# Token list of a mixture-of-experts decoder layer: one-hots built for eight units at a time, codes multiplied into the row side

## The edit

Units are handled in 32 groups of G = 8. The column numbers are laid out eight times, [P, HI, 8], and the low parts, high parts and codes of both choices are copied to bf16 tensors [P, NT, 2]. For each group one `tensor_tensor` compares 128 x 8 elements (`by_row`) and one 256 x 8 elements (`block_of`), the eight values of the group being broadcast along the columns. The code is now multiplied into the row side (`coded`): in three of four groups by ScalarE, eight activations `Copy` with a scale for each partition, each reading and writing every eighth element of the tile; in one of four by VectorE in one `tensor_tensor`. TensorE does the same 256 matmuls; both operands are now read with a step of eight elements (16 bytes). Buffers hold four groups, and semaphores count groups.

```diff
--- before.py
+++ after.py
@@ -1307,28 +1307,29 @@
 
     NT, CAP = D["T"] // P, D["CAP"]
     HI = NE * CAP // P
-    R, RA = 6, 2
-    U = 2 * NT
-    SHARE = 6
+    U, G, R = 2 * NT, 8, 4
+    N = U // G
     BIAS = 127 - NT // 2
+    ON_DVE = [k for k in range(N) if k % 4 == 3]
+    ON_ACT = [k for k in range(N) if k % 4 != 3]
     with ExitStack() as ctx:
         sb, ps, sem = allocators(nc, ctx, "disp_")
-        column, columns = sb("column", [P, HI], I32), sb("columns", [P, HI], BF16)
+        column, columns = sb("column", [P, HI, G], I32), sb("columns", [P, HI, G], BF16)
         place, power = sb("place", [P, NT], I32), sb("power", [P, NT], I32)
-        row1, unit = sb("row1", [P, 1]), sb("unit", [P, 1])
-        code, code_minus = sb("code", [P, NT]), sb("code_minus", [P, NT])
-        low_minus, high_minus = [[sb(f"{n}{i}", [P, NT]) for i in range(2)] for n in ("low_minus", "high_minus")]
-        by_row, block_of = ([sb(f"{n}{k}", [P, m], BF16) for k in range(R)] for n, m in (("by_row", P), ("block_of", HI)))
-        row_gap, block_gap = ([sb(f"{n}{k}", [P, m]) for k in range(RA)] for n, m in (("row_gap", P), ("block_gap", HI)))
-        row_a, block_a = ([sb(f"{n}{k}", [P, m], BF16) for k in range(RA)] for n, m in (("row_a", P), ("block_a", HI)))
+        row1, code = sb("row1", [P, 1]), sb("code", [P, NT])
+        low, high, code_of = (sb(n, [P, NT, 2], BF16) for n in ("low", "high", "code_of"))
+        by_row = [sb(f"by_row{k}", [P, P, G], BF16) for k in range(R)]
+        coded = [sb(f"coded{k}", [P, P, G], BF16) for k in range(R)]
+        block_of = [sb(f"block_of{k}", [P, HI, G], BF16) for k in range(R)]
         codes, number, nothing = sb("codes", [P, HI]), sb("number", [P, HI]), sb("nothing", [P, HI])
         upper = sb("upper", [P, HI], I32)
         code_sum = ps("code_sum", [P, HI])
-        numbered, link, built, spaced, shaped, summed, tail_out = (
-            sem(n) for n in ("numbered", "link", "built", "spaced", "shaped", "summed", "tail_out"))
-        ON_ACT = [u for u in range(U) if u % SHARE == SHARE - 1]
-        ON_DVE = [u for u in range(U) if u % SHARE != SHARE - 1]
+        numbered, link, rows_built, built, coded_dve, coded_act, summed, tail_out = (
+            sem(n) for n in ("numbered", "link", "rows_built", "built", "coded_dve", "coded_act", "summed", "tail_out"))
         powers = power[:, :].bitcast(F32)
+
+        def of_group(t, k, n):
+            return t[:, :, :].rearrange("p n i -> p (n i)")[:, G * k:G * k + G].unsqueeze(1).broadcast_to([P, n, G])
 
         with nc.Block() as block:
             @block.sync
@@ -1339,7 +1340,7 @@
 
             @block.gpsimd
             def _(pool):
-                nc.gpsimd.iota(column[:, :], [[1, HI]], base=0, channel_multiplier=0).then_inc(numbered, 1)
+                nc.gpsimd.iota(column[:, :, :], [[1, HI], [0, G]], base=0, channel_multiplier=0).then_inc(numbered, 1)
                 pool.wait_ge(numbered, 1)
 
             @block.vector
@@ -1352,21 +1353,22 @@
                 chain.step(v.tensor_copy(row1[:, :], C["number"][:, 0:1]))
                 chain.step(v.tensor_scalar(row1[:, :], row1[:, :], 1.0 / P, 1.0, ALU.mult, ALU.add))
                 chain.step(v.tensor_scalar(code[:, :], powers, row1[:, :], None, ALU.mult))
-                chain.step(v.tensor_scalar(code_minus[:, :], code[:, :], -1.0, None, ALU.mult))
-                chain.step(v.memset(unit[:, :], 1.0))
                 for i in range(2):
-                    chain.step(v.tensor_scalar(low_minus[i][:, :], C["low"][i][:, :], -1.0, None, ALU.mult))
-                    chain.step(v.tensor_scalar(high_minus[i][:, :], C["high"][i][:, :], -1.0, None, ALU.mult))
+                    chain.step(v.tensor_copy(low[:, :, i], C["low"][i][:, :]))
+                    chain.step(v.tensor_copy(high[:, :, i], C["high"][i][:, :]))
+                    chain.step(v.tensor_copy(code_of[:, :, i], code[:, :]))
                 dve.wait_ge(numbered, 1)
-                chain.step(v.tensor_copy(columns[:, :], column[:, :]))
-                for d, u in enumerate(ON_DVE):
-                    n, i, k = u // 2, u % 2, d % R
-                    if d >= R:
-                        dve.wait_ge(summed, ON_DVE[d - R] + 1)
-                    v.tensor_scalar(by_row[k][:, :], columns[:, 0:P], C["low"][i][:, n:n + 1], None, ALU.is_equal)
-                    v.tensor_scalar(block_of[k][:, :], columns[:, :], C["high"][i][:, n:n + 1], code[:, n:n + 1],
-                                    ALU.is_equal, ALU.mult).then_inc(built, 1)
-                dve.wait_ge(summed, U)
+                chain.step(v.tensor_copy(columns[:, :, :].rearrange("p h g -> p (h g)"), column[:, :, :].rearrange("p h g -> p (h g)")))
+                for k in range(N):
+                    if k >= R:
+                        dve.wait_ge(summed, k - R + 1)
+                    v.tensor_tensor(by_row[k % R][:, :, :], columns[:, 0:P, :], of_group(low, k, P), ALU.is_equal).then_inc(rows_built, 1)
+                    v.tensor_tensor(block_of[k % R][:, :, :], columns[:, :, :], of_group(high, k, HI), ALU.is_equal).then_inc(built, 1)
+                    if k in ON_DVE:
+                        dve.wait_ge(rows_built, k + 1)
+                        v.tensor_tensor(coded[k % R][:, :, :], by_row[k % R][:, :, :], of_group(code_of, k, P), ALU.mult)\
+                            .then_inc(coded_dve, 1)
+                dve.wait_ge(summed, N)
                 chain.step(v.tensor_copy(codes[:, :], code_sum[:, :]))
                 chain.step(v.tensor_scalar(upper[:, :], codes[:, :].bitcast(I32), 16, None, ALU.logical_shift_right))
                 chain.step(v.tensor_copy(number[:, :], upper[:, :]))
@@ -1377,38 +1379,27 @@
 
             @block.scalar
             def _(act):
-                def gaps(a):
-                    n, i, k = ON_ACT[a] // 2, ON_ACT[a] % 2, a % RA
-                    need(act, shaped, a - RA + 1)
-                    nc.scalar.activation(row_gap[k][:, :], columns[:, 0:P], ACT.Abs, bias=low_minus[i][:, n:n + 1])
-                    nc.scalar.activation(block_gap[k][:, :], columns[:, :], ACT.Abs, bias=high_minus[i][:, n:n + 1])\
-                        .then_inc(spaced, 1)
-
-                act.wait_ge(link, 13)
-                gaps(0)
-                for a, u in enumerate(ON_ACT):
-                    n, k = u // 2, a % RA
-                    if a + 1 < len(ON_ACT):
-                        gaps(a + 1)
-                    act.wait_ge(spaced, a + 1)
-                    if a >= RA:
-                        act.wait_ge(summed, ON_ACT[a - RA] + 1)
-                    nc.scalar.activation(row_a[k][:, :], row_gap[k][:, :], ACT.Relu, bias=unit[:, :], scale=-1.0)
-                    nc.scalar.activation(block_a[k][:, :], block_gap[k][:, :], ACT.Relu, bias=code[:, n:n + 1],
-                                         scale=code_minus[:, n:n + 1]).then_inc(shaped, 1)
+                for k in ON_ACT:
+                    act.wait_ge(rows_built, k + 1)
+                    if k >= R:
+                        act.wait_ge(summed, k - R + 1)
+                    for u in range(G):
+                        n = (G * k + u) // 2
+                        last = nc.scalar.activation(coded[k % R][:, :, u], by_row[k % R][:, :, u], ACT.Copy, scale=code[:, n:n + 1])
+                    last.then_inc(coded_act, 1)
 
             @block.tensor
             def _(pe):
-                for u in range(U):
-                    if u in ON_ACT:
-                        a = ON_ACT.index(u)
-                        pe.wait_ge(shaped, a + 1)
-                        row, blocks = row_a[a % RA], block_a[a % RA]
+                for k in range(N):
+                    pe.wait_ge(built, k + 1)
+                    if k in ON_DVE:
+                        pe.wait_ge(coded_dve, ON_DVE.index(k) + 1)
                     else:
-                        d = ON_DVE.index(u)
-                        pe.wait_ge(built, d + 1)
-                        row, blocks = by_row[d % R], block_of[d % R]
-                    nc.tensor.matmul(code_sum[:, :], row[:, :], blocks[:, :], start=u == 0, stop=u == U - 1).then_inc(summed, 1)
+                        pe.wait_ge(coded_act, ON_ACT.index(k) + 1)
+                    for u in range(G):
+                        last = nc.tensor.matmul(code_sum[:, :], coded[k % R][:, :, u], block_of[k % R][:, :, u],
+                                                start=k + u == 0, stop=k == N - 1 and u == G - 1)
+                    last.then_inc(summed, 1)
```

## What the kernel has to compute

```python
loc1 = jnp.cumsum(m1, axis=0) - 1.0
loc2 = jnp.cumsum(m2, axis=0) - 1.0 + m1.sum(0, keepdims=True)
m1 = m1 * (loc1 < C)
m2 = m2 * (loc2 < C)
...
buf = jnp.zeros((N_EXPERTS, C, D), x.dtype)
buf = buf.at[top1, s1].set(x, mode='drop')
buf = buf.at[top2, s2].set(x, mode='drop')
h = jax.nn.relu(jnp.einsum('ecd,edf->ecf', buf, w1) + b1[:, None, :])
```

## Baseline

| | before |
|---|---|
| median of 3 executions | 5761.31 us (5759.67 to 5765.2) |
| profiled execution, its own time | 5762.09 us |
| span of the profile | 5760.4 us |
| busy: PE, PEld, DVE, ACT, POOL | 93%, 73%, 73%, 60%, 35% |
| first build of a unit to last matmul's end, `dispatch` | 3907.7 to 3998.0 us |
| granted TensorE clock in that stretch | 0.50 |

### Profiler output for the unedited kernel

The page is one execution under the profiler, slowest core; times in us unless marked ns, Lnnn a source line. Parts: engine busy times, 40 slices in busy tenths (PEclk is TensorE's granted clock), DMA queues, the critical chain, the costliest instruction groups (busy, mean ns, idle before and its releaser), DMA issues. The chain is left out here.

```text
span 5760.4 us, 147941 instructions
## 1 busy us (share of the span) xinstructions
PE 5380.1 (93%) x44315; PEld 4184.1 (73%) x44316; DVE 4199.9 (73%) x11654; ACT 3449.5 (60%) x7739; POOL 2039.4 (35%) x1753
## 2 busy tenths in 40 slices
PE   0899999979999999799999999976999999999998
PEld 0677777757777777577777777742888888888887
DVE  7898999867777777688888888878555555555554
ACT  4788888758888888567677676745323222323222
POOL 0322222223343334244444444420333343333433
PEclk9999999989999999999999999985999999999999
DMA  5777777746666666466666666633222222222221
GB/s 155 178 185 184 182 184 184 180 126 182 182 185 184 186 184 184 117 181 173 176 180 169 180 173 176 180 87 44 37 55 54 37 52 56 33 47 56 41 39 24
DMA packets 631701, 750.54 MB, mean 130 GB/s; under 512 B 143364, under 2 KB 560333, under 8 KB 631473
## 3 DMA queue, kind: packets, MB, share of 16 engines
q1 hardware_dynamic: 575136, 679.62, 45.1%
q0 software_dynamic: 49152, 63.10, 6.9%
q10 hardware_dynamic: 7184, 5.00, 0.4%
HBM read 476.49 MB, written 272.24 MB: 130 GB/s over the span
## 5 line engine op out<-in xcount | busy, mean ns | idle before, releaser
L1537 PE MATMUL exp_res<-exp_w,exp_hT 128*128 128x256 f32 x4096 | 925.9, 379 | 0.0
L1537 PEld LDWEIGHTS exp_res<-exp_w,exp_hT 128*128 128x128 f32 x4096 | 769.2, 190 | 98.5
L1730 POOL DMA_INDIRECT out_dram<-exp_gated,exp_token x256 | 406.1, 1586 | 993.9 <-DVE exp_gated L1704 373.7
L831 ACT ACTIVATE F_probs<-F_scoreT 128x512 f32<-128x512 f32 x1024 | 585.8, 592 | 233.6 <-PE F_scoreT L658 233.3
L940 DVE TENSOR_REDUCE F_tops<-F_score 128x2 f32<-128x512 f32 x1024 | 684.4, 687 | 52.9 <-PE F_score L686 36.0
L940 DVE TENSOR_REDUCE A_tops<-A_score 128x3 f32<-128x384 f32 x1024 | 528.4, 554 | 62.2 <-PE A_score L676 54.2
L1593 ACT ACTIVATE exp_lone<-exp_lead 128x256 f32<-128x256 f32 x256 | 98.2, 384 | 770.8 <-PE exp_lead L1547 752.4
L831 ACT ACTIVATE A_probs<-A_scoreT 128x384 f32<-128x384 f32 x1024 | 451.1, 488 | 28.5 <-PE A_scoreT L646 15.1
L1587 ACT ACTIVATE exp_hT<-exp_hT,exp_b 128x512 f32<-128x512 f32 x512 | 339.3, 712 | 92.6 <-DVE exp_hT L1673 92.6
L658 PE MATMUL F_scoreT<-QS,KS 98*128 98x256 bf16 x2048 | 365.4, 275 | 9.7 <-ACT F_probs L831 1.5
L686 PE MATMUL F_score<-KS,QS 96*128 96x256 bf16 x2048 | 362.8, 274 | 8.6 <-DMA KS<-d_k 7.6
(11 more groups left out here) (366 smaller groups left out, 14061.9 us busy)
## 6 DMA issues: line engine op xcount, KB each, us to landing
QS<-d_q SPq DMA_DIRECT2D x384, 192.0 KB, 3.7
KS<-d_k SPq DMA_DIRECT2D x256, 192.0 KB, 4.0
QS<-d_q SPq DMA_DIRECT2D x384, 128.0 KB, 3.8
KS<-d_k SPq DMA_DIRECT2D x256, 128.0 KB, 4.0
d_q<-A_q_parts SPq DMA_DIRECT2D x64, 384.0 KB, 3.6
d_k<-A_k_parts SPq DMA_DIRECT2D x64, 384.0 KB, 3.9
QS<-d_q SPq DMA_DIRECT2D x384, 64.0 KB, 3.6
d_q<-X_q_parts SPq DMA_DIRECT2D x64, 384.0 KB, 2.7
```

Of the source, the lines that this page charges most:

```text
L831: nc.scalar.activation(probs[m % 2][0:KR, at:at + HB, :].rearrange("p u x -> p (u x)"), scoreT[i % TB][0:KR, 0:HB * TCOL], ACT.Exp)\
L1537: last = mm(res[t][:, s, :], hT[par][:, f, (2 * t + s) * P:(2 * t + s + 1) * P], w2[k][:, f, :], start=begin and f == fs[0], stop=f == BY_ ...
L1730: nc.gpsimd.indirect_dma_start(out, bass.IndirectOffsetOnAxis(token[j % (2 * XB)][:, s:s + 1], 0), gated[par][:, s, :], None, bounds_check ...
```

## Forecast, written ahead of the run

VectorE was taken to bound the old 90 us stage; in the new one all three engines come near 60 us. With filling 4, cast 2 and step 3 that made 69 us, 21 less: 5740 us, range 5727 to 5764.

## Measured

Slower: a run takes 0.66% more time than it did.

The changed kernel takes 5799.75 us (median of 6 executions, 5798.43 to 5801.26; before: 5758.77 to 5765.2) against 5760.53 us for the kernel before (6 executions as well): 39.2 us or 0.66% slower, ratio 1.0066 with a 95% interval of 1.0055 to 1.0076. The profiled execution has a span of 5798.0 us against 5760.4.

A forecast was written before the change was run, and what follows sets the result against it.

The forecast's parts named there:

- VectorE bounds the old stage: From first build to last matmul, 90.3 us: VectorE builds 214 units without a gap, one each 0.42 us; TensorE mostly waits.
- The bf16 comparisons run at half of the f32 price: VectorE's all-bf16 two-input operations: half of f32's 1.04 ns an element, 0.06 us beside each; 1.7 us for a group's two comparisons.
- VectorE has 60 us of work: VectorE in the changed stage: 32 x 1.7 us for comparisons plus 8 x 0.6 us for products of codes, 60 us.
- ScalarE has 60 us: ScalarE in the changed stage: 192 activations of 128 columns, near 0.31 us from start to start, so 60 us.
- TensorE at most 59 us: TensorE in the changed stage: 0.23 us a unit at clock 0.50 when nothing holds it, so at most 59 us.
- The step may cost a little: The step of 16 bytes in what ScalarE and TensorE read or write: a possible small cost, 3 us.
- Filling adds 4 us: Filling and draining groups in the changed stage: 4 us added.
- the larger cast 2 us: The column cast, 2048 columns now, before 256 in 0.29 us: 2 us added.
- The strongest other way: Comparisons at f32's 1.04 ns an element: VectorE needs 114 us, time about 5787 us; slower outcomes in all had 0.17.
- TensorE at double cost: TensorE paying double for the 16-byte step, said to do much the same, about 5787 us; slower in all 0.17.
- the same 9 us beside it: Additions to the stage beside the engines' work: filling and draining 4 us, column cast 2 us, 16-byte step 3 us.
- the forecast stage of 69 us: The stretch from first build to last matmul: 69 us in sum instead of 90, 21 us less.

## Afterwards

### Why the prediction was wrong

The main cause of the 39 us: in the changed layout the elements that TensorE and ScalarE take lie 16 bytes apart, and at that step each element costs both engines about double (TensorE: at the clock of 0.50 that it had here). TensorE needs 0.46 us a unit where packed operands took 0.21 us at the same clock of 0.50 ((1.86 - 0.42) / 7 in a burst of eight), so 256 units take 117.5 us. ScalarE needs 0.57 us an activation where packed ones took 0.29 us. With both engines on packed pieces and nothing else changed the stage lasted 62.8 us; as changed it lasts 125.2 us, and it was 90.3 us before.

Point by point, by what the prediction said:

- *VectorE bounds the old stage, one unit each 0.42 us.* Right: VectorE had no idle time there over the 90.3 us.
- *The bf16 comparisons run at half of the f32 price; VectorE has 60 us of work.* Right. Comparisons of 1024 and 2048 elements take 692 and 1219 ns, 0.51 ns an element more, and the stage with packed operands, bound by VectorE, took 62.8 us. The Trainium skill, page "VectorE: DVE Perf Modes", section "What auto-detection actually checks", says that a two-input operation gets the doubled rate if every tensor is 16-bit with a step of 1 or -1. The traces agree: with one value repeated along the innermost dimension the same comparisons took 1215 and 2281 ns.
- *ScalarE has 60 us, TensorE at most 59 us.* Right for packed operands alone: 192 activations at 0.29 us are 56 us, and with TensorE alone on packed operands its 256 matmuls were busy for 50.5 us (part of them at a clock above 0.50). Both prices had been read from rows with packed operands and were put on operands with a step of 16 bytes.
- *The step may cost a little: 3 us.* This is the step that failed. It costs 62.4 us (125.2 less 62.8). It was sized without any row with such a step, and as an addition beside three engines that all stood at 60 us, where any doubling of one engine sets the stage.
- *Filling adds 4 us, the larger cast 2 us.* Filling was near right, a little high: 62.8 us for the packed stage, 60 us of it VectorE's. The cast's term was twice too large. The start of the stage grew by 3.5 us: 0.94 us is the cast, 2.35 us is the first `tensor_scalar` (2.75 us, before 0.40), which ends with GpSimd's longer iota (2.69 us, before 0.35). That term was not foreseen.
- *The strongest other way was VectorE at the f32 price, 114 us, or TensorE at double cost, near 5787 us.* Its own terms add up to more: 114 us and the same 9 us beside it are 123 us of stage, near 5794 us. The second half is what happened; all slower outcomes together had a chance of 0.17, and it named TensorE alone. ScalarE doubles too. With TensorE alone on packed operands the stage still took 113.9 us, with ScalarE alone 120.8 us. So a repair of one of the two would have left the kernel slower than before.

In sum the time came from the stage, 34.9 us, and its start, 3.5 us: together 38.4 us in the profiled executions, whose spans differ by 37.6 us. The medians differ by 39.2 us.

The Trainium skill, page "Advanced Engine Details and Errata", section "Memory Cachelines", says that SBUF has lines of 16 bytes and that at least two accesses must fall in a line to hide its latency. ScalarE's traces agree: at a step of 16 bytes an activation took 0.57 us, at 8 bytes 0.30 us, packed 0.29 us. TensorE's agree at clock 0.50 (0.46, 0.23 and 0.21 us a matmul of 256 columns). At clock 1.00 they do not: with 8 bytes, two elements to a line, it still took 0.23 us where packed operands took 0.11 us, and the measurement decides. The Trainium skill's page "SBUF — State Buffer", in the note on cachelines under "Door 1", puts a step of 8 bf16 elements among the free ones; here that very step, 16 bytes, doubled both engines' cost, and here too the measurement decides.

With groups of four units, a step of 8 bytes, the same design was 20.8 us faster than the kernel before it (ratio 0.9962, 0.9948 to 0.9976): a gain of the size predicted for the eight (21 us less) could be had without the 16-byte step. That the two sizes agree so well is partly chance: the forecast stage of 69 us held 3 us for the step and 60 us of VectorE, where the four-unit stage, 67.8 us, held some 67 us of VectorE.

### What to carry to other kernels

A price read from a row holds for that row's access pattern too: when a change makes one engine's operands fit by giving another engine a step, look for a row with that step before the sum, and where there is none, let a doubled price stand as a case of its own on every engine that reads or writes the tensor. In a stage in which several engines come out at the same load, a price that doubles on any one of them sets the end; here either of two was enough. Interleaving bf16 data for VectorE's sake paid four wide (two elements in 16 bytes: stage 67.8 us), and not eight wide (125.2) or with each one-hot packed (118.0). Even four wide it paid because VectorE set the pace: 256 matmuls at the measured 0.23 us are 59 us (an estimate), and at clock 1.00 packed operands would need half of that.

### What the runs showed of the hardware

- TensorE's price went away when the moving operand was packed. With only the stationary operand at a step of 16 bytes the median record of a weight load grew from 98 to 144 ns (mostly at a clock of 1.00; at 0.50 packed loads have 147 ns too, in the run with eight packed one-hots), and the stage took 63.4 instead of 62.8 us.
- From one matmul of 256 moving bf16 columns to the next TensorE took 0.21 us packed at a clock of 0.50 (1.2 GHz) and 0.11 us at 1.00 (2.4 GHz); at a step of 8 bytes 0.23 us at either clock; at 16 bytes 0.46 us at 0.50. So the higher clock, which halves the packed price, gave nothing at 8 bytes. ScalarE's activation of 128 bf16 columns took 0.29 us packed, 0.30 us at 8 bytes and 0.57 us at 16.
- With moving operands 16 bytes apart TensorE issued matmuls for 110 us without a gap (3925.72 to 4035.85 us in the changed kernel) and the granted clock stayed at 0.50. With packed ones it rose (0.92 from 3930 to 3940 us, with idle gaps between groups), and eight matmuls went from 1.86 to 1.03 us; at a step of 8 bytes it was 1.00 from 3934 us on, 10 us after the first matmul. Why it stays low at the larger step, and what that step costs at the high clock, no run shows.
- A `tensor_scalar` of 128 columns, int32 in and out, took 2.75, 2.52 and 1.92 us (in the changed kernel, with four units to a group, and with eight packed one-hots) beside an iota of 2.69, 2.47 and 1.87 us that began 0.02 to 0.03 us earlier, and 0.40 us in the kernel before beside one of 0.35 us. The next `tensor_scalar` of the same size and type, with no iota beside it, took 0.23 us in all four. The Trainium skill's page "SBUF — State Buffer", section "Who interferes with whom", says that GpSimd shares a pair of ports with VectorE, and that against a VectorE operation in one of its two-port modes whoever issues first keeps the pair for the whole instruction; these four pairs agree.
